# A gated recurrence whose small TensorE products move their 8 columns four times

## The diff under test

All reset products of the high half and all update products write four copies of their result, in PSUM columns 128 apart: `four_sums` names the step's 8 columns in each quarter of the bank, and `four_times` reads the same 8 moving columns four times. Only one quarter is read later, as before. The reset products of the low half, the hidden products and the input and bias products stay as they were.

```diff
+            def four_sums(gate, par, sg, o):
+                v = (bank_r, bank_z)[gate][par][:, :].rearrange("p (k t o b) -> p k t o b", k=4, o=KC, b=B)
+                return v[:, :, sg, o, :]
+
+            def four_times(moving):
+                return moving.rearrange("p (k b) -> p k b", k=1).broadcast_to([P, 4, B])
+
...
                     def state_products(gate, part, half):
                         for o in range(KC):
                             for kc in range(KC):
-                                last = nc.tensor.matmul(step_sums(gate, par, sg, o), weights(ws, part, kc, gate, o),
-                                                        half_columns(half, q, kc), start=False, stop=True,
-                                                        skip_group_check=True)
+                                to, moving = step_sums(gate, par, sg, o), half_columns(half, q, kc)
+                                if (gate, half) != (R, low):
+
+                                    to, moving = four_sums(gate, par, sg, o), four_times(moving)
+                                last = nc.tensor.matmul(to, weights(ws, part, kc, gate, o), moving,
+                                                        start=False, stop=True, skip_group_check=True)
                         return last
```

## The program it belongs to

```python
# x: (8, 512, 256), h0 = cond_1024: (8, 256); w_W: (512, 512), wx_W and wh_W: (256, 256)
def step(h, x_t):
    fused = sigmoid(concatenate([x_t, h], axis=-1) @ w_W + w_b)
    hidden_state, output_state = split(fused, 2, axis=-1)      # reset gate, update gate
    memory_state = x_t @ wx_W + wx_b + hidden_state * (h @ wh_W + wh_b)
    h_new = output_state * h + (1.0 - output_state) * tanh(memory_state)
    return h_new, h_new
_, hs = lax.scan(step, h0, swapaxes(x, 0, 1))                  # 512 steps, one behind the other
return x + swapaxes(hs, 0, 1)
```

## The kernel as it stood

| what | value |
|---|---|
| median of 3 runs | 894.09 us (892.11 to 894.84) |
| profiled execution, its own time | 894.82 us |
| profiled execution, span | 892.7 us |
| TensorE matmuls: busy, share | 799.5 us, 90%, 20,806 of them |
| TensorE weight loads: busy, share | 718.6 us, 80% |
| VectorE, ScalarE, GpSimd | 59%, 43%, 26% |
| granted TensorE clock, mean | 0.513 |
| granted clock in the 40 slices | 0.9 in the first, 0.5 in the other 39 |
| chain that ended last, by engine | PE 62%, DVE 16%, ACT 15%, issue 5% |

### One profiled run, no edit

The page is one execution under the profiler, slowest core; times in us unless marked ns, Lnnn a source line. Parts: engine busy times, 40 slices in busy tenths (PEclk is TensorE's granted clock), DMA queues, the critical chain, the costliest instruction groups (busy, mean ns, idle before and its releaser), DMA issues.

```text
span 892.7 us, 51482 instructions
## 1 busy us (share of the span) xinstructions
PE 799.5 (90%) x20806; PEld 718.6 (80%) x20806; DVE 528.1 (59%) x2720; ACT 383.9 (43%) x2185; POOL 235.2 (26%) x1047
## 2 busy tenths in 40 slices
PE   3999999999999999999999999999999999999997
PEld 2888888888888888888888888888888888888887
DVE  5565655655656556556555555566555555565565
ACT  3444444444444444444444444444444444444443
POOL 3222222222222222222222222222222222222222
PEclk9555555555555555555555555555555555555555
DMA  2000000000000000000000000000000000000000
GB/s 92 3 12 12 12 12 0 12 12 12 12 12 0 12 12 12 12 0 12 12 12 12 12 0 12 12 12 12 6 6 12 12 12 12 0 12 12 12 6 6
DMA packets 10231, 10.26 MB, mean 11 GB/s; under 512 B 1264, under 2 KB 9712, under 8 KB 10224
## 3 DMA queue, kind: packets, MB, share of 16 engines
q1 hardware_dynamic: 9936, 10.10, 3.6%
q10 hardware_dynamic: 288, 0.07, 0.0%
HBM read 5.97 MB, written 4.19 MB: 11 GB/s over the span
## 4 chain that ended last, share of the span: by engine, by line
PE 62%; DVE 16%; ACT 15%; issue 5%; DMA 1%; SPq 0%; POOL 0%; ACTq 0%; POOLq 0%; DVEq 0%
PE bank_r L487 29%; PE bank_z L487 18%; DVE highs L389 15%; PE bank_c L499 14%; ACT bank_mix L294 10%; ACT bank_mix L298 5%; DMA wi<-w_input 1%; DVE wi L374 0%; DVE tops L330 0%; PE bank_c L446 0%; PE bank_z L446 0%; PE bank_r L446 0%; SPq L186 0%; ACT wi L273 0%; SPq L177 0%
## 5 line engine op out<-in xcount | busy, mean ns | idle before, releaser
L487 PEld LDWEIGHTS bank_r<-highs,ws 128*128 128x128 f16 x4096 | 148.3, 105 | 155.4 <-DVE highs L389 155.4
L384 DVE TENSOR_TENSOR_SCAN bank_memory<-reset_row,bank_c 128x48 f32<-128x48 f32 x512 | 134.4, 263 | 217.3 <-ACT reset_row L290 217.3
L487 PE MATMUL bank_r<-highs,ws 128*128 128x8 f16 x4096 | 191.7, 170 | 75.0 <-DVE highs L389 36.3
L245 POOL TENSOR_TENSOR unscaled<-carry,shrink 128x16 f32<-128x16 f32 x512 | 114.1, 223 | 547.5 <-DVE carry L391 547.5
L316 ACT ACTIVATE carry<-carry 128x16 f32<-128x16 f32 x512 | 116.5, 228 | 206.4 <-DVE carry L391 200.8
L389 DVE TENSOR_TENSOR_SCAN highs<-bank_mix,carry 128x48 f16<-128x48 f32 x512 | 131.8, 257 | 120.0 <-ACT bank_mix L298 120.0
L487 PE MATMUL bank_z<-highs,ws 128*128 128x8 f16 x4096 | 181.6, 168 | 0.0
L290 ACT ACTIVATE reset_row<-bank_r 128x16 f32<-128x16 f32 x512 | 98.3, 192 | 160.2 <-PE bank_r L487 160.2
L487 PEld LDWEIGHTS bank_z<-highs,ws 128*128 128x128 f16 x4096 | 148.8, 104 | 0.0
L499 PE MATMUL bank_c<-pairs,ws 128*128 128x16 f16 x2048 | 143.8, 191 | 0.0
L294 ACT ACTIVATE bank_mix<-bank_z 128x16 f32<-128x16 f32 x512 | 86.0, 168 | 126.9 <-PE bank_z L487 126.9
(11 more groups left out here) (73 smaller groups left out, 817.3 us busy)
## 6 DMA issues: line engine op xcount, KB each, us to landing
X<-x SPq DMA_DIRECT2D x33, 128.0 KB, 2.1
y<-X SPq DMA_DIRECT2D x32, 128.0 KB, 1.7
ws<-w_state SPq DMA_DIRECT2D x2, 384.0 KB, 3.7
wi<-w_input SPq DMA_DIRECT2D x2, 384.0 KB, 6.0
bias<-bias ACTq DMA_DIRECT2D x1, 64.0 KB, 4.2
h_sb<-h ACTq DMA_DIRECT2D x1, 8.0 KB, 3.6
```

Of the source, the lines that this page charges most:

```text
L245: nc.gpsimd.tensor_tensor(unscaled[:, new, :], state(new), state_shrink.broadcast_to([P, G]), ALU.mult).then_inc(unscaled_ready, 1)
L384: nc.vector.tensor_tensor_scan(memory, reset_row[:, :], memory_sums(par, sg), 0.0, ALU.mult, ALU.add).then_inc(memory_ready, 1)
L487: last = nc.tensor.matmul(step_sums(gate, par, sg, o), weights(ws, part, kc, gate, o), half_columns(half, q, kc), start=False, stop=True, ...
```

## A guess before measuring

The prediction took the chain of 512 recurrence steps through TensorE, ScalarE and VectorE as the bound. From 894 us it took 10 us for the full clock and gave 1 to 2 us back for slow steps: 886 us, range 880 to 904.

## Timing with the edit

The edit cost 0.82% of the run time.

| | before | after |
|---|---|---|
| median | 894.30 us (4 runs) | 901.21 us (900.81 to 901.78, 4 runs) |
| ratio to before | 1 | 1.0082, 95% interval 1.0065 to 1.0100 |
| profiled execution: own time, span | 894.82, 892.7 us | 901.78, 899.5 us |
| granted clock, mean | 0.513 | 0.513 |

The kernel became slower by 6.9 us, 13.5 ns for each of the 512 steps. The medians of both columns come from the same comparison.

A forecast was written before the change was run, and what follows sets the result against it.

The forecast's parts named there:

- rival: Clock stays at 0.50, update sigmoid 20 ns later in each step, on the chain: 10 us added, 904 us; slower 0.28.
- I expect the clock to open for most of the span: TensorE, some 1,290 columns a step after about 800: full clock for most of the span, giving 886 us.
- What the full clock is worth: Between update sigmoids, 1.68 us at 1.00 and 1.70 us at 0.50: 0.02 us a step, 10 us over 512.
- wide products don't space the stream: Twelve update products, 26 ns each at 1.2 GHz: 32 columns are 26.7 ns, so their spacing hardly grows.
- The price of the later end: Last update product ends 24 columns later, 20 ns at 1.2 GHz; on the chain 512 x 0.02 = 10 us.
- the full clock absorbs the later end: At full clock tanh waits for the reset scan, so 10 ns on the update side should be absorbed.

## Looking back

### Why the prediction was wrong

The forecast was 886 us, 8 us faster, because the wide products were to open TensorE's clock; its rival was 904 us, with the clock left at 0.50 and the end of each step's last update product 24 columns later. The rival is what happened, with 901.21 us.

- **The main cause: one product's end.** The last update product of a step takes 20 ns longer by the profile (188 ns for 32 columns, 168 ns for 8, at a granted clock of 0.50), ScalarE's update sigmoid waits for it and starts 18 ns later in the step, and the tanh stands behind that sigmoid. With only this one product wide the kernel took 901.32 us; with all the others wide and this one narrow it took 894.63 us, beside 894.71 us before. That accounts for all of the loss.
- **The step that failed: "I expect the clock to open for most of the span".** The mean granted clock was 0.513 before and after. The count of columns in a step, from about 800 to about 1,290 (the kernel's loops give 832 and 1,312), was taken as if more were enough, with nothing in the trace to say so. The only stretch at 1.00 with steps in it came right behind input products of 64 columns, and in the third step it was over. That stretch told against the forecast as much as for it: it showed that the steps let the clock go, not what it would take to hold it. Nor was the clock "still" at 1.00 there, as the prediction read it. The profile shows 1.00 from 18 to 20 us of the kernel before, too, but the 64-column products of that time start 53 ns apart, as they do later at 0.50 (49 ns on average in the last row below), and the eight at 22.00 us, in the second step, 30 ns apart. So the input products ahead of the steps ran at 1.2 GHz, and the clock rose only in the first step, which began at 19.4 us; the first record of the clock that the trace has begins at 20.2 us:

```profile
18.00:20.00 2.00, 2.00 (x51) 2.00 (x49) 0.00 (x0) 0.00 (x0) 0.65 (x2) 1.00 0.00 0
...
18.38 1.25 PE L446 MATMUL bank_z<-xsplit,wi 128*128 128x64 bf16 x20
...
22.00 0.40 PE L446 MATMUL bank_c<-xsplit,wi 128*128 128x64 bf16 x8
...
23.70 0.59 PE L446 MATMUL bank_c<-xsplit,wi 128*128 128x64 bf16 x8
```

- **What the full clock is worth was nearly right.** The prediction read 0.02 us a step from two neighbouring update sigmoids at either clock, 10 us in all. With the wide products (all but the last) and six more products of 64 columns in the idle time of each step, the clock stayed at 0.999 and the kernel took 885.95 us for 894.71; the steps fell from 1.700 to 1.683 us, so 8.5 of these 8.8 us. That 0.02 came so close is in part luck, for it is the difference of two times rounded to 0.01 us. With the six products but all state products at 8 columns the clock stayed at 0.50 and the kernel took 895.61 us, so it is not the six products that made it faster. The gain is little, for twice the clock. The early part of a step waits for VectorE, which has the low half of the state at 0.30 us of the step at both clocks, and the first low reset product loads its weights at 0.36 us. From there to the reset sigmoid it took 0.312 us at 0.50 and 0.296 us at 1.00, which is nearly the whole gain, and the update products' weight loads went from 26.6 ns apart to 25.0 ns only. The Trainium skill, "TensorE: Matmul & The Clock Gate", section "Wait — 56ns, not 53.3ns?", says that starts of matmuls are never closer than about 25 ns however few columns they have; these traces agree, with 25.0 ns at 1.00 (0.570 to 0.770 us of the step for eight). What holds them 26.6 ns apart at 0.50 is not shown.
- **That wide products don't space the stream was right.** Eight update products took 0.213 us from first to ninth weight load with 32 columns and with 8, both at 0.50. With only the eight reset products of the high half wide the kernel took 894.56 us. The four copies in PSUM cost nothing that can be measured.
- **The price of the later end was a little high.** 20 ns on the chain were to give 10 us. The tanh waits for the later of two: 0.034 us behind the end of the reset scan, or 0.08 us behind the start of the update sigmoid. Before, the two stood together (1.155 + 0.034 and 1.108 + 0.081 us), so hardly any of the 20 ns could go into slack there: the tanh started 17 ns later. VectorE's scan behind it started only 13 ns later (1.390 to 1.402 us), for a reason that is not shown, and the step grew by 13 ns: 512 x 0.0133 = 6.8 us, of 6.9 measured.
- **That the full clock absorbs the later end was right, but of no use here.** With the gap filled, 32 or 8 columns in the last update product made 885.99 and 885.95 us: the tanh waited for the reset scan, which ended 0.034 us before it in both.

Open is by what rule the clock is granted. The traces show four corners at the same 512 steps: narrow products and an unfilled gap 0.513, wide products alone 0.513, the filled gap alone 0.513 (with TensorE recorded busy all the time), both together 1.00. How few of either would still do was not tried. Open, too, are 12 of 32 further executions of the kernel before, and one of ten with the filled gap alone, that read a mean clock of 1.00 without a trace: they took 894.09 to 895.73 us, about as long as those at 0.513 (894.39 to 895.25 us for the kernel before). If TensorE had the full clock in them, it was worth nothing there. But a reading of 1.00 can be false, as that from 18 to 20 us above, and with the wide products and the filled gap the full clock is seen in the starts themselves: 25.0 ns apart for the update products, and 29 ns for the input products of 64 columns, which are 53 ns apart before.

### What to carry to other kernels

A wider matmul in a stream of small ones can be free, but its extra columns count in full where another engine waits for its end: leave the last product ahead of each wait narrow. Before counting on the clock, find a stretch of the trace in which the same work held it; a stretch where it fell in the midst of the work says that more is needed, not how much. Check a clock that the profile reports against the distance between the starts of wide matmuls. And price the full clock from the steps, not from the ratio of the clocks: here 1.2 to 2.4 GHz was worth 1%, since a part of the step waits for VectorE and the small products only went from 26.6 to 25.0 ns apart.

### What was not expected of the hardware

- A TensorE recorded busy for 100.00 of 100 us was granted 0.50 all along (8-column state products with the gap filled, 895.61 us), and one recorded busy for 88.12 of 100 us was granted 1.00 (wide products and filled gap). The busy share of the profile doesn't tell what the clock will be.
- Six more products of 64 columns a step, 3,072 over the span, cost 0.9 us at 0.50 (895.61 beside 894.74 us), and in the trace the step stayed at 1.700 us: they don't hold up the next step.
- The profile shows a clock of 1.00 from 18 to 20 us of the kernel before, while 64-column products start 53 ns apart, as at 0.50.
